# Moving the query/key fold, two contexts, the first statistics and the FFN weight rounding out of the fold block and in among the products that follow

### What does this kernel compute?

```python
x = x + tanh(g_xattn[0]) * L0_xattn(layernorm(x), ctx, Wq, Wk, Wv, Wo, bo)
x = x + tanh(g_ffn[0])   * L0_ffn(layernorm(x), W_in, b_in, W_out, b_out)   # rounded weights
x = x + tanh(g_xattn[1]) * L1_xattn(layernorm(x), ctx, mask, Wq, Wkv, Wout, b_out)
x = x + tanh(g_ffn[1])   * L1_ffn(layernorm(x), W_fc, W_proj)               # five spiking steps
# attention, per head:  softmax((x Wq)(ctx Wk)^T / 8) (ctx Wv) Wo
# L0_ffn rounding of a weight: s = 127 / max|w|;  w_q = round(w * s) / s
```

### What does the change do?

The fold block keeps the v/o fold and contexts 0 and 1. SP loads Wv and Wo, then context 0 and context 1, each as soon as its own buffer is zeroed, then Wq and Wk (layer 0), contexts 2 and 3, and two groups of x. The FFN weights are not loaded there.

In `attention`, among the 20 value products of octet 0: PE turns halves of Wq and Wk (layer 0) behind products 4, 6, 8 and 10, folds q/k in two halves behind 13 and 15, and turns contexts 2 and 3 behind 18, through the banks pT, pS[2] and pO, which are free until the slots. ACT and DVE make the copies and the low parts between their evictions; statistics of x group 0 move behind product 9 and its normalisation behind 13. PE waits for the last low part ahead of turning x. Layer 1's centring of Wq moves to POOL. x comes in groups of four batches: groups 0 and 1 in the fold block, group t+2 at the start of slot t on SP. W_in and W_out are loaded in slot 1 of layer 0, W_in is turned in slot 5, largest weights and scales taken behind slot 7, rounding behind slot 11, W_out scaled back behind slot 15, W_in turned back in slot 17. The semaphores used up are cleared at the start of the FFN. The order of the next layer's weight loads there becomes o, v, q, k.

```diff
@@ fold_weights
-                load_weights(sp, p, w, loaded)
-            sp.wait_ge(padded, CTX)
+                load_weights(sp, p, w, loaded, "vo")
             for g in range(CTX):
+                sp.wait_ge(sem["padded"], g + 1)
                 load_context(sp, ctx, ctx_dram, g)
+                if layer == 0 and g == 1:
+                    load_weights(sp, p, w, loaded, "qk")
+            if layer == 0:
+                load_x(sp, p, w, 0)
+                load_x(sp, p, w, 1)
...
+            pe.wait_ge(loaded[turn], 16)
+            for half in range(2):
+                for j in range(4):
+                    c = 4 * half + j
+                    last = nc.tensor.transpose(turn_banks[half][:, j, :], raw[turn][:, 128 * c:128 * c + 128],
+                                               p["ident"][:, :])
+                last.then_inc(sem["turned"], 1)
+            for g in range(2):
+                pe.wait_ge(ctx["c_in"][g], 16)
+                turn_context(nc, p, ctx, ctx_banks[g], g)
+            for n in "vo":
                 pe.wait_ge(loaded[n], 16)
+            pe.wait_ge(sem["turned_out"], 2)
+            for half in range(2):
+                for j in range(4):
+                    for odd in range(2):
+                        rows = slice(64 * odd, 64 * odd + 64)
+                        last = nc.tensor.matmul(banks[2 * half + odd][:, j, :], hd["v"][rows, 4 * half + j, :],
+                                                hd["o"][rows, 4 * half + j, :], start=True, stop=True)
+                last.then_inc(sem["folded"], 1)
@@ attention, sync
+            if layer == 0:
+                sp.wait_ge(w_turned, 4)
+            else:
+                sp.wait_ge(folded, 2)
             fetch(0)
             for t in range(BATCH):
                 group, n = t // GROUP, MADE[t]
+                if layer == 0 and t + 2 < GROUPS:
+                    load_x(sp, p, w, t + 2)
+                if layer == 0 and t == 1:
+                    sp.dma_start(WT[:, :, :].rearrange("p c n -> p (c n)"), ffn["W_in"]).then_inc(f_in, 16)
+                    sp.dma_start(ffn["WOUT"][:, :, :], ffn["W_out"].rearrange("(c p) n -> p c n", p=128)).then_inc(f_in, 16)
@@ attention, tensor
-            pe.wait_ge(tiled, 4 * CTX)
-            pe.wait_ge(chi_out, CTX)
-            pe.wait_ge(clo_out, CTX)
+            pe.wait_ge(tiled, 8)
+            for n in range(BLOCKS):
+                wait(pe, first_out[n % 2], n // 2 - 1)
+                make_values(first_banks[n % 4], n).then_inc(first_made, 1)
+                if layer == 0 and n in (4, 6, 8, 10):
+                    turn_weight("q" if n < 8 else "k", n // 2 % 2)
+                if n == 13:
+                    fold(0)
+                if n == 15:
+                    fold(1)
+                if n == 18:
+                    later_context(2)
+                    later_context(3)
+            pe.wait_ge(alo_out, 4)
+            turn_x(0)
...
+                if layer == 0 and t == 5:
+                    pe.wait_ge(x_done, t - 1)
+                    pe.wait_ge(f_in, 32)
+                    for c in range(FC):
+                        last = nc.tensor.transpose(pO[:, 128 * c:128 * c + 128], WT[:, c, :], p["ident"][:, :])
+                    last.then_inc(f_turned, 1)
...
+                    if layer == 0 and t == 5:
+                        pe.wait_ge(f_copied, 1)
+                    if layer == 0 and t == 17:
+                        pe.wait_ge(f_done, 1)
@@ attention, vector
-            statistics(0)
-            normalise(0)
...
+                if n == 9:
+                    statistics(0)
+                if n == 13:
+                    normalise(0)
+                if n == 15:
+                    fold_lo(0)
+                if n == 17:
+                    fold_lo(1)
...
+                if layer == 0 and t == 7:
+                    largest_weights()
+                if layer == 0 and t == 11:
+                    round_weights()
+                if layer == 0 and t == 15:
+                    scale_weights()
@@ attention, gpsimd
-            if layer == 1:
-                nc.gpsimd.sem_clear(range(min(p["spent"]), max(p["spent"]) + 1))
...
+            if layer == 1:
+                pool.wait_ge(loaded["q"], 16)
+                body = hd["q"][:, :, 0:CH - 1]
+                nc.gpsimd.tensor_tensor(body, body, hd["q"][:, :, CH - 1:CH].to_broadcast([128, INNER_CHUNKS, CH - 1]),
+                                        ALU.subtract).then_inc(centred, 1)
             inverse_deviation(0)
+            for g in range(2, CTX):
+                tile_context(nc, pool, ctx, g)
             add_bias(0)
```

More of the change, by code:

```diff
@@ L160, in fold_weights @@
         sem = {n: tmp.enter_context(nc.semaphore(f"{n}_{layer}")) for n in
-               ("params_in", "turned", "turned_out", "folded", "hi_done",
-                "lo_done", "gate_done")}
+               ("padded", "params_in", "turned", "turned_out", "folded", "hi_done", "lo_done", "gate_done")}
         if layer == 0:
[L164 to L174, removed]
+            p["spent"] += [n.num for n in sem.values()]
         block = tmp.enter_context(nc.Block())
@@ L191, in _ @@
                 sp.wait_ge(p["bias_sent"], 16)
[L192 to L196, removed]
         @block.gpsimd
@@ L215, in _ @@
             pe.wait_ge(p["const"], 4)
[L216 to L223, removed]
-                pe.wait_ge(loaded[n], 16)
[L225 to L238, removed]
-                last.then_inc(f_back, 1)
-            pe.wait_ge(sem["turned_out"], 2 * len(turn))
-            if layer == 1:
-                pe.wait_ge(centred, 1)
-            for n, (left, right) in enumerate((("k", "q"), ("v", "o"))):
-                if n == 1:
-                    for g in range(2):
-                        pe.wait_ge(ctx["c_in"][g], 16)
-                        turn_context(nc, p, ctx, ctx_banks[g], g)
-                for half in range(2):
-                    step = 2 * n + half
-                    wait(pe, sem["lo_done"], 2 * (step - 1))
-                    for j in range(4):
-                        for odd in range(2):
-                            rows = slice(64 * odd, 64 * odd + 64)
-                            last = nc.tensor.matmul(banks[2 * (step % 2) + odd][:, j, :],
-                                                    hd[left][rows, 4 * half + j, :], hd[right][rows, 4 * half + j, :],
-                                                    start=True, stop=True)
-                    last.then_inc(sem["folded"], 1)
@@ new lines, in fold @@
+            def fold(half):
+                if layer == 0:
+                    pe.wait_ge(w_turned_out, 4)
+                else:
+                    pe.wait_ge(loaded["k"], 16)
+                    pe.wait_ge(centred, 1)
+                for j in range(4):
+                    for odd in range(2):
+                        rows = slice(64 * odd, 64 * odd + 64)
+                        last = nc.tensor.matmul(fold_banks[half][odd][:, j, :], hd["k"][rows, 4 * half + j, :],
+                                                hd["q"][rows, 4 * half + j, :], start=True, stop=True)
+                last.then_inc(folded, 1)
@@ L535, in _ @@
+            pe.wait_ge(alo_out, 4)
+            turn_x(0)
+            for n in range(BLOCKS, FIRST):
+                wait(pe, first_out[n % 2], n // 2 - 1)
+                if n == BLOCKS:
+                    pe.wait_ge(ahi_out, 4)
+                make_keys(first_banks[n % 4], 0, n - BLOCKS).then_inc(first_made, 1)
             for i in range(2):
@@ new lines, in _ @@
+            for n in range(1, BLOCKS, 2):
+                dve.wait_ge(first_made, n + 1)
+                rows = tile_rows(n // QUARTERS)
+                wait(dve, sent[n % RING], 16 * (n // RING))
+                nc.vector.tensor_copy(ST[0:rows, n % RING, :], first_banks[n % 4][0:rows, :]).then_inc(first_out[1], 1)
+                if n == 9:
[6 more added lines that the diff above has]
+                    fold_lo(1)
```

266 lines of the change are left out of this document (145 added, 121 removed).

### What does the profiler show before the change?

The page is one execution under the profiler, slowest core; times in us unless marked ns, Lnnn a source line. Parts: engine busy times, 40 slices in busy tenths (PEclk is TensorE's granted clock), DMA queues, the critical chain, the costliest instruction groups (busy, mean ns, idle before and its releaser), DMA issues. The chain is left out here.

```text
span 1532.1 us, 26867 instructions
## 1 busy us (share of the span) xinstructions
PE 1433.0 (94%) x9092; PEld 1192.7 (78%) x9092; DVE 1073.8 (70%) x2303; ACT 897.9 (59%) x1902; POOL 638.9 (42%) x763
## 2 busy tenths in 40 slices
PE   6999999999999999668989999999999999978996
PEld 5888888888888877438878888888888888767884
DVE  5667767676766678698756666676667676764886
ACT  3666666666666664590046666666666666536662
POOL 2234434443434334672013444333444333446885
PEclk9999999999999999798989999999999999998998
DMA  9544434444444432200055444444444444210011
GB/s 273 179 152 137 152 131 148 139 142 152 131 158 126 157 112 83 71 1 1 27 160 162 131 158 135 157 129 154 135 153 137 150 128 153 89 54 7 28 34 42
DMA packets 196448, 182.66 MB, mean 119 GB/s; under 512 B 12177, under 2 KB 193425, under 8 KB 196305
## 3 DMA queue, kind: packets, MB, share of 16 engines
q1 hardware_dynamic: 195744, 180.91, 37.5%
q10 hardware_dynamic: 576, 0.13, 0.0%
HBM read 95.74 MB, written 85.25 MB: 118 GB/s over the span
## 5 line engine op out<-in xcount | busy, mean ns | idle before, releaser
L895 POOL TENSOR_TENSOR PN<-E,RC 128x512 f32<-128x512 f32 (+1 forms) x384 | 336.4, 904 | 504.5 <-DVE RC L853 504.5
L809 DVE TENSOR_REDUCE MX<-pS 128x6 f32<-128x462 f32 (+1 forms) x384 | 222.0, 578 | 278.6 <-PE pS L570 278.6
L659 ACT ACTIVATE G<-pP 128x308 f32<-128x308 f32 (+1 forms) x488 | 208.5, 428 | 243.7 <-PE pP L511 243.5
L605 PE MATMUL pO<-work,PT 128*128 128x128 f32 (+1 forms) x2560 | 331.0, 277 | 15.9 <-ACT PT L708 15.9
L605 PEld LDWEIGHTS pO<-work,PT 128*128 128x128 f32 (+1 forms) x2560 | 309.3, 192 | 22.9 <-issue 20.5
L570 PE MATMUL pS<-G,XT 128*128 128x462 f32 (+1 forms) x768 | 324.4, 507 | 0.0
L699 ACT ACTIVATE E<-E 128x462 f32<-128x462 f32 (+1 forms) x384 | 209.4, 545 | 116.1 <-DVE E L819 107.3
L509 PE MATMUL pP<-Chi,Ahi 128*128 128x308 f32 x496 | 239.2, 482 | 1.4 <-ACT G L659 1.2
L819 DVE TENSOR_TENSOR E<-pS,MX 128x462 f32<-128x462 f32 (+1 forms) x384 | 223.4, 582 | 9.1 <-issue 0.2
L708 ACT ACTIVATE PT<-pT 128x512 f32<-128x512 f32 (+1 forms) x384 | 200.0, 521 | 42.1 <-PE pT L590 42.0
L851 DVE TENSOR_REDUCE SM<-E 128x16 f32<-128x1232 f32 x128 | 183.5, 1434 | 46.2 <-ACT E L699 45.3
(11 more groups left out here) (179 smaller groups left out, 1956.3 us busy)
## 6 DMA issues: line engine op xcount, KB each, us to landing
values<-ST SPq DMA_DIRECT2D x256, 256.0 KB
work<-values SPq DMA_DIRECT2D x512, 128.0 KB
values<-ST SPq DMA_DIRECT2D x64, 208.0 KB
work<-values SPq DMA_DIRECT2D x128, 104.0 KB
C<-in_ctx SPq DMA_DIRECT2D x32, 154.0 KB
out<-s_O SPq DMA_DIRECT2D x16, 256.0 KB, 2.3
work<-in_L_xattn_Wq SPq DMA_DIRECT2D x2, 512.0 KB, 6.9
work<-in_L_xattn_Wkv SPq DMA_DIRECT2D x2, 512.0 KB, 7.2
```

The source lines that it names most:

```text
L605: last = nc.tensor.matmul(pO[:, 0:CH], PT[0:rows, c, :], V[(t - 1) % VRING][0:rows, tile, CH * hh:CH * hh + CH], start=c == 0, stop=c == C ...
L659: return nc.scalar.activation(G[0:live, g % 2, :, head, :], bank[0:live, 0:KEYCOLS].rearrange("p (b k) -> p b k", k=KEYS), ACT.Copy)
L809: nc.vector.tensor_reduce(MX[:, h0:h1], pS[u][:, 0:(h1 - h0) * KEYS].rearrange("p (h k) -> p h k", k=KEYS), X_AXIS, ALU.max).then_inc(max_ ...
L895: nc.gpsimd.tensor_tensor(out, e, scale, ALU.mult).then_inc(prob_ready, 1)
```

### How long did it take before?

| | us |
|---|---|
| median of three runs | 1533.81 |
| the profiled execution, its own time | 1533.88 |
| its span, first to last instruction | 1532.1 |
| mean granted TensorE clock, share of full | 0.975 |
| PE busy | 1433.0 (94%) |
| DVE busy | 1073.8 (70%) |
| ACT busy | 897.9 (59%) |
| POOL busy | 638.9 (42%) |

### What did the forecast say?

TensorE, busy 94% of the span, bounds the product stage; the fold block is serial with idle engines. Layer 0's 2.2 plus layer 1's 2.0 made 4.2 us off 1533.81: 1529.6 us, range 1526.5 to 1532.5.

### What happened to the run time?

The edit hardly moved the run time (-0.24%).

The changed kernel takes 1530.22 us (median of 20 runs, 1526.78 to 1532.75) against 1533.87 (20 runs, 1531.34 to 1537.29): a ratio of 0.9976 [0.9968, 0.9984], 3.65 us less. The difference is clear of the interval, and it is within the 0.5% that stood for "the same". Forecast were 1529.6 us. The profiled execution took 1529.73 us, its span is 4.2 us shorter than before.

A forecast was written before the change was run, and what follows sets the result against it.

The forecast's parts named there:

- Layer 0's block: Layer 0 up to its first product: at 17.4 us (14.1 to 18.1) instead of 26.04, 8.6 sooner.
- Layer 0's product stage: Layer 0, first product to first score maximum: 25.97 + 5.5 = 31.5 us, with 5.1 of moved work on PE.
- The 0.4 for the wait for the last low part: End of layer 0's product stage: PE waits for the last Alo before turning x, 0.4 us (0 to 1.5).
- the dip of 1.85: First three product blocks of layer 0: clock starts low after PE idles, costing 1.85 us in both kernels.
- SP's loads of x and the turns in slots 5 and 17: Layer 0's slots: x loads cost 0 (0 to 1), turns 0.56 and about 0.3, together 0.9 us (0.7 to 2).
- The rounding: DVE behind slots 7, 11 and 15: 1.9, 2.5 and 0.9 us fit its idle time, costing nothing, at the edge in the second.
- The bound of 2.5: Layer 0's slots: the rounding costs up to 2.5 us if DVE's idle time does not cover it.
- Layer 1: First product near 768.2, 5.2 sooner within the layer; product stage 26.56 + 3.2 = 29.8; gain 2.0 us (1 to 4).
- the first: Rival, both fold blocks: more idle time won and folds warm, 3.3 and 1.4 us more, 1524.9 (1523 with warm stage); chance 0.20.
- The second: Rival: DVE late behind the last Alo (1.1 more per layer) and rounding uncovered (2.5) eat the gain, about 1534; chance 0.15.
- The third: Rival, product stages: clock falls at the first turns and stays low until the keys, 17.5 us, 1547; chance 0.06.
- The fourth: Rival, layer 0's fold block: SP issuing x keeps its end late; at 20 us 2.6 is lost, 1532; chance 0.04.

The follow-up runs named there:

- The fillers: Changed kernel with useless transposes of the identity matrix in TensorE's idle times of both fold blocks: 1525.42 us, ratio to the kernel before 0.9949.

### Why the prediction came out, and where its steps missed

The total was right (4.2 forecast, 3.65 measured), but partly by luck, as errors cancel. In the two first profiles, 4.2 us apart, layer 0's attention gave 1.0 (2.2 forecast), the stretch between the layers 1.7 (nothing forecast) and layer 1 1.4 (2.0 forecast). The mechanism that the change was made for, idle time of the blocks won and moved work paid in the stages, came out as forecast in layer 0 up to slot 0: 3.06 us for 3.1.

- **Layer 0's block**: 17.4 forecast, 18.18 measured, just outside its own range (14.1 to 18.1). Context 0 was there at 10.42, as forecast for the last input; but both contexts' turns lay behind the landing (1.61 us, not 0.4), so the fold started at 11.96 instead of 10.8. The fold took 3.75 (3.79 forecast), and from its end to the first product it was 2.5 (2.8).
- **Layer 0's product stage**: 31.5 forecast, 30.77 measured (29.22 where the clock did not dip). The moved work was sized rightly, 5.1 us: stage 29.22 at full clock less 25.97 - 1.85 before is 5.10. The 0.4 for the wait for the last low part did not come: PE has no gap ahead of x's turn at 38.78. And the dip of 1.85 that both kernels were to share was 1.55 here.
- **SP's loads of x and the turns in slots 5 and 17**: 0, 0.56 and 0.3 forecast, 0.0, 0.48 and 0.28 measured.
- **The rounding: the step that failed.** "Nothing, at the edge in the second" was forecast. Measured were 1.49 us at slot 12, and 0.3 at slot 8, of which 0.2 came back in the next slot. The rounding took 4.2 us, not 2.5, because its duration was taken from the earlier trace rows, where GpSimd had nothing to do, and laid into a stretch where GpSimd normalises. The scaling back took 2.45 us instead of 0.87 for the same reason and just fitted. The bound of 2.5 held the price. Layer 0's attention kept 1.0 us, not 2.2.
- **Between the layers**: nothing was forecast. The 1.7 us that came hang on the clearing of semaphores ahead of GpSimd's first normalisation: without it the stretch took 129.73 us in one profile, as before. With it, the size varies from profile to profile (128.00 to 128.99 against 129.8). The prediction saw the clearing as 0.3 us of GpSimd's time, with some 3 to spare, and gave it no effect.
- **Layer 1**: first product 768.2 forecast, 768.19 measured, which is luck: the block was 0.5 longer than forecast (12.5), and it began 0.5 sooner, as the 1.7 us between the layers outweighed the 1.2 that layer 0 fell short. Stage 29.8 forecast, 29.86 measured. Gain 2.0 forecast, 1.4 in the first profile, 2.0 in the mean of six.
- **Rivals**: the first (idle time and cold clock) did not happen by itself, since the fold ran cold in both layers. The fillers show that a warm block and stage can be had, but at other sizes than it had: 2.8 us in layer 0, where it had 3.3 and 1.85, and 4.1 in layer 1, where it had 1.4. The second happened in its rounding half. The third falls: the granted clock was 1.00 through every turned weight of the stage. The fourth falls: SP was through at 11 us.

### What carries over to other kernels?

Before taking work out of a serial stretch, look for a wait in that stretch that it could fill: in layer 1 the fold in the wait for the contexts was worth 2.8 to 4.1 us more than the fold among the products, by the mean of the table. Idle time of VectorE is a cover for a tensor_scalar only where GpSimd is quiet; take the duration of a moved instruction from a row with the same neighbour. And where PE idles ahead of a long run of matmuls, price the clock: a stage of the same instructions took 29.2, 30.8 or 31.6 us.

### What did the runs show of the hardware that was not expected?

The order in which VectorE and GpSimd start decides who waits: 0.23 or 1.11 us for the same 128x64 subtraction. Where one of GpSimd's short copies (CAST, 0.23 us, at 152.15 in the kernel that rounds ahead of the sums) fell among the rounding instructions, these took 0.24 and 0.27 us; beside its tensor_tensor with two inputs one took up to 1.12. And the speed of the first products behind 2.5 us of idle PE was not the same from one execution of the same code to the next; behind 4.3 to 4.4 us the granted clock was 0.50 all four times it was seen.
